# The scalings of z and x2 moved from VectorE to GpSimd in a one-core decoder layer

## The chip, the cores and the metric

The kernel runs on one core of a Trainium2 chip. The metric is the device time in microseconds of one execution; smaller is better.

## The reference, cut to what matters

One decoder layer works on x of 2 x 512 tokens by 128 features: linear attention, cross-attention to a context of 77 tokens, and a mixture of eight experts (two per token) with a shared expert. Each of the three stages is a residual with a layer norm, and the cross-attention normalises its own input once more:

```python
def _layernorm(x, axis=-1, eps=1e-05):
    m = jnp.mean(x, axis=axis, keepdims=True)
    v = jnp.var(x, axis=axis, keepdims=True)
    return (x - m) / jnp.sqrt(v + eps)
...
x = _layernorm(x + _L0_attn_ref(x, ...), axis=-1)
x = _layernorm(x + _L0_xattn_ref(x, ctx_768, ...), axis=-1)
x = _layernorm(x + _L0_ffn_ref(x, ...), axis=-1)
```

In the kernel z is the normalised input of the cross-attention (both norms before it folded into one factor), and x2 is the output of the second norm: each is (r - mean) times a reciprocal deviation.

## The kernel before, in words

The 1024 tokens are eight tiles of 128 tokens on the 128 partitions. A tile goes through linear attention (step i), cross-attention (step i+1) and the experts (steps i+2 and i+3), so three or four tiles are in work at a time. Each engine has a function `step(i)` that lists its pieces in a fixed order, `at(lag, piece)` calling the piece for tile i - lag; an engine takes its pieces strictly in that order, and semaphores tie the engines together. Preparation of the context and the weights is woven into the first steps.

The pieces that matter here, for a tile t:

- VectorE `norm1(t)` (line 1091) makes r1 and its mean and variance mv1; GpSimd `rsqrt1(t)` (line 420) makes rstd1 from it by two small additions or products and a power; VectorE `scale_z(t)` (line 1102, instruction L1106) makes z; TensorE `turn_z(t)` (L801) transposes it into bank b0; ScalarE copies it out twice (`xn_full` L571, `xn_round` L576, the second rounded); GpSimd `xn_rest(t)` (L437) makes the rest xnT_low. TensorE `scores(t, 0)` waits for xnT_low before its first product (G_high with xnT_high).
- VectorE `norm2(t)` (L1125 and on) makes r2 and mv2; GpSimd `rsqrt2(t)` (L450, L452) makes rstd2; VectorE `scale_x2(t)` (L1133) makes x2; TensorE `turn_x2(t)` (L848) transposes it; ScalarE copies it out (L599, L604); GpSimd `x2_rest(t)` (L464) makes x2T_low; TensorE `up(t, 0)` waits for that.
- On TensorE the order around them is `turn_z`, `up 6, 7, 8`, `turn_x2(t)`, `scores(t+1, 0)`, `down 1`, `logits(t)`, `turn_hidden 3`, `prefix(t+2, 0)`, `scores(t+1, 1)` and so on.
- On GpSimd the order is `outer` twice (L402, kv), `rsqrt2(t)`, `xn_rest(t+1)`, `outer_rest` (L407, kv_low), `x2_rest(t)`, ..., and at the end of the step `rsqrt1`. `prefix(t+2, 0)` on TensorE waits for the first kv_low.

z has one buffer, r1, rstd1 and x2 have two, r2, mv1 and mv2 one each. These lines tie TensorE to GpSimd after the second norm:

```python
def scores(t, g):
    h0, h1 = HEADS[g]
    if g == 0:
        if is_first(t):
            prepared(pe, split)
        pe.wait_ge(xn_low_ready, nth(t))
```

## Time and profile before

| what | value |
|---|---|
| time, median of 3 runs | 204.06 us |
| the three runs | 197.35, 204.06, 208.17 us |
| profiled execution: its own time | 197.11 us |
| profiled execution: span from first to last instruction | 195.4 us |
| busy: TensorE, its weight loads, VectorE, ScalarE, GpSimd | 180.4, 159.6, 141.2, 125.3, 114.1 us |
| one turn of the middle of the run | 18.28 us |

A busy share is an average over the run. In the middle of the run the same pattern repeats from tile to tile, and the window from 96.73 to 115.02 us is one such turn: it is the place to ask which wait ends last. Times in a timeline count from the start of the span. Records of neighbouring instructions on one engine overlap a little, as a pipelined engine starts the next before the last has ended.

### The profile page before, as it was taken

What the parts mean: (1) busy time and instruction counts of PE and PEld (TensorE: products, weight loads), DVE (VectorE), ACT (ScalarE), POOL (GpSimd) and SP (SyncE); (2) the same over time, 40 slices, a digit from 0 to 9 for tenths busy, and PEclk for the clock granted to TensorE, in tenths of its full rate; (3) what the DMA queues carried; (4) which work ended last, traced back from release to release, by engine and by line L of the source; (5) the groups of instructions that cost most, each with busy time, mean ns of one, the idle gap of its engine ahead of it and who ended that gap; (6) DMA issues with size and microseconds to landing.
All of it is one profiled execution on the core that took longest, in us unless ns stands there. A gap on an engine that the chain in (4) does not pass through costs nothing.

```text
span 195.4 us, 3863 instructions
## 1 busy us (share of the span) xinstructions
PE 180.4 (92%) x1188; PEld 159.6 (82%) x1188; DVE 141.2 (72%) x482; ACT 125.3 (64%) x500; POOL 114.1 (58%) x203
## 2 busy tenths in 40 slices
PE   6899989886989999999999999999999999999691
PEld 6797778774869889989899899889898888987580
DVE  2865763965896798599679977986898586575642
ACT  2238336966875897589559947975897479354240
POOL 3629868588859657774786588558657424130101
PEclk9999999999799999999999999999999999999999
DMA  4996000000000000000000000000000000000000
GB/s 116 337 412 265 3 15 0 2 18 1 0 0 17 0 2 0 18 0 0 3 27 0 2 18 27 0 0 5 13 2 3 15 0 0 3 13 0 0 13 13
DMA packets 3787, 6.67 MB, mean 34 GB/s; under 512 B 555, under 2 KB 2552, under 8 KB 3768
## 3 DMA queue, kind: packets, MB, share of 16 engines
q1 hardware_dynamic: 3624, 6.42, 9.5%
q8 instruction: 9, 0.15, 0.3%
q14 instruction: 10, 0.08, 0.1%
q10 hardware_dynamic: 144, 0.02, 0.1%
HBM read 5.91 MB, written 0.52 MB: 33 GB/s over the span
## 4 chain that ended last, share of the span: by engine, by line
PE 79%; DVE 8%; ACT 4%; DMA 4%; issue 2%; POOL 1%; SPq 1%; POOLq 0%; DVEq 0%
PE c L688 23%; PE b L688 18%; PE y L688 14%; PE c L884 6%; PE aS L688 5%; PE b L829 5%; PE aM L688 5%; DMA wv_sb<-in_wv 4%; ACT probs L584 2%; PE b L848 1%; DVE hid L1172 1%; DVE o_in L1076 1%; SPq L310 1%; ACT hT L621 1%; ACT th L613 1%
## 5 line engine op out<-in xcount | busy, mean ns | idle before, releaser
L584 ACT ACTIVATE probs<-b,top 128x77 f32<-128x77 f32 x128 | 40.2, 350 | 0.8 <-DVE top L1114 0.8
L445 POOL TENSOR_TENSOR probs<-probs,rden 128x462 f32<-128x462 f32 (+1 forms) x24 | 21.0, 875 | 24.1 <-DVE rden L1120 24.1
L688 PE MATMUL y<-wdown_sb,hT 128*128 128x128 f32 x224 | 32.9, 278 | 0.0
L621 ACT COPY hT<-c 128x384 f32<-128x384 f32 (+1 forms) x40 | 18.7, 467 | 21.1 <-PE c L884 21.1
L688 PEld LDWEIGHTS y<-wdown_sb,hT 128*128 128x128 f32 x224 | 29.8, 191 | 1.5
L584 ACT ACTIVATION_READ_ACCUMULATOR probs<-b,top 128x1 f32 x128 | 29.5, 232 | 0.0
L688 PE MATMUL c<-wup_high,x2T_high 128*128 128x384 f32 x72 | 28.2, 392 | 1.2 <-ACT hT L621 1.0
L613 ACT ACTIVATE th<-c 128x192 f32<-128x192 f32 x72 | 25.2, 352 | 6.4 <-PE c L688 5.7
L1164 DVE SCALAR_TENSOR_TENSOR act_g<-th,c 128x192 f32<-128x192 f32 x72 | 23.4, 341 | 6.5 <-ACT th L613 6.4
L688 PE MATMUL c<-wup_low,x2T_high 128*128 128x384 f32 x72 | 24.5, 340 | 0.0
L688 PE MATMUL c<-wup_high,x2T_low 128*128 128x384 f32 x72 | 24.4, 339 | 0.0
L1172 DVE SCALAR_TENSOR_TENSOR hid<-act_g,comb,c 128x192 f32<-128x192 f32 x64 | 24.1, 407 | 0.4
L884 PE MATMUL c<-ident,hid 128*128 128x128 f32 x112 | 19.3, 277 | 2.8 <-DVE hid L1172 2.8
L407 POOL TENSOR_TENSOR kv_low<-kv,kv_high 128x512 fp32r<-128x512 f32 x16 | 20.5, 1282 | 0.6 <-ACT kv_high L551 0.6
L402 POOL TENSOR_TENSOR kv<-phi,v 128x512 f32<-128x512 f32 x16 | 17.0, 1086 | 4.7 <-DVE phi L1061 4.2
L688 PE MATMUL b<-VW,PT 128*128 128x128 f32 x160 | 19.2, 275 | 0.0
L688 PEld LDWEIGHTS b<-VW,PT 128*128 128x128 f32 x160 | 18.6, 192 | 0.0
L688 PEld LDWEIGHTS c<-wup_high,x2T_high 128*128 128x128 f32 x72 | 14.0, 194 | 5.4 <-ACT hT L621 4.4
L884 PEld LDWEIGHTS c<-ident,hid 128*128 128x128 f32 x112 | 13.5, 143 | 4.4 <-DVE hid L1172 4.0
L1114 DVE TENSOR_REDUCE top<-b 128x6 f32<-128x462 f32 (+1 forms) x24 | 13.9, 578 | 3.8 <-PE b L688 3.8
L551 ACT CAST kv_high<-kv 128x512 fp32r<-128x512 f32 x16 | 10.0, 626 | 8.8 <-POOL kv L402 8.8
L829 PE MATMUL b<-ident,probs 128*128 128x128 f32 x80 | 13.3, 281 | 1.0 <-POOL probs L445 1.0
(171 smaller groups left out, 406.1 us busy)
## 6 DMA issues: line engine op xcount, KB each, us to landing
wup_sb<-in_wup SPq DMA_DIRECT2D x3, 576.0 KB, 10.0
wdown_sb<-in_wdown SPq DMA_DIRECT2D x1, 896.0 KB, 12.6
q_sb<-in_q SPq DMA_DIRECT2D x1, 581.0 KB, 6.1
wo_sb<-in_wo SPq DMA_DIRECT2D x1, 512.0 KB, 7.6
x_sb<-in_x SPq DMA_DIRECT2D x1, 512.0 KB, 8.4
out<-out_sb SPq DMA_DIRECT2D x8, 64.0 KB, 1.6
xTt<-in_xT SPq DMA_DIRECT2D x7, 64.0 KB, 2.5
k_sb<-in_k SPq DMA_DIRECT2D x1, 384.8 KB, 4.9
```

Of the source, the lines that this page charges most:

```text
L402: pool.tensor_tensor(kv[:, halves(j), :, :], k_, v_, ALU.mult).then_inc(kv_ready, 1)
L407: pool.tensor_tensor(kv_low[:, j, :], kv[:, halves(j), :, :].rearrange("p h e d -> p (h e d)"), kv_high[:, j, :].bitcast(F32), ALU.subtrac ...
L445: pool.tensor_tensor(w, w, rden[:, h0:h1].unsqueeze(2).to_broadcast([P, h1 - h0, S]), ALU.mult).then_inc(p_ready, 1)
L584: last = act.activation(probs[:, h * S:(h + 1) * S], (b0, b1, b0)[g][:, (h - h0) * S:(h - h0 + 1) * S], ACT.Exp, bias=top[:, h:h + 1], acc ...
L613: act.activation(th[:, e % 3, :], c[e % 3][:, 0:HALF], ACT.Tanh, scale=0.5).then_inc(th_ready, 1)
L621: act.copy(hT[:, p, 0:w], c[2 * p % 3][:, 0:w]).then_inc(hT_ready, 1)
L688: return pe.matmul(ps, lhsT, rhs, start=start, stop=stop)
L829: last = pe.transpose((b1, b0, b1)[g][:, (j - j0) * P:(j - j0 + 1) * P], probs[:, j * P:(j + 1) * P], ident[:, :])
L884: last = pe.transpose(c[2 * p % 3][0:w, j * P:(j + 1) * P], hid[:, p, j * P:j * P + w], ident[:, :])
L1114: dve.tensor_reduce(top[:, h0:h1], ps, X, ALU.max, negate=True).then_inc(max_ready, 1)
L1164: dve.scalar_tensor_tensor(act_g[:, e % 3, :], th[:, e % 3, :], 1.0, c[e % 3][:, 0:HALF], ALU.add, ALU.mult).then_inc(gated_ready, 1)
L1172: dve.scalar_tensor_tensor(hid[:, e // 2, e % 2 * HALF:(e % 2 + 1) * HALF], act_g[:, e % 3, :], comb[:, e:e + 1] if e < E else 0.5, c[e % ...
```

## The change

The two scalings become GpSimd instructions. `scale_z(t)` stands right behind `rsqrt1(t)`, `scale_x2(t)` right behind `rsqrt2(t)`. VectorE, which no longer makes them, waits where it reuses or reads their buffers: `norm1` for the z before, `norm2` for the x2 before, `norm3` for its x2. The orders, which the functions `step` made, are written out as one list for each engine; but for the moved pieces each list is the order of before.

```diff
@@ gpsimd
+            def scale_z(t):
+
+                pool.wait_ge(rstd1_ready, nth(t))
+                wait_before(pool, zT_done, t)
+                pool.tensor_scalar(z[:, :], r1[:, t % 2, :], mv1[:, 0:1], rstd1[:, t % 2, 1:2], ALU.subtract,
+                                   ALU.mult).then_inc(z_ready, 1)
...
+            def scale_x2(t):
+
+                pool.wait_ge(rstd2_ready, nth(t))
+                if t > 1:
+                    pool.wait_ge(r3_ready, t - 1)
+                    pool.wait_ge(x2T_done, t - 1)
+                pool.tensor_scalar(x2[:, t % 2, :], r2[:, :], mv2[:, 0:1], rstd2[:, 0:1], ALU.subtract,
+                                   ALU.mult).then_inc(x2_ready, 1)
...
+            scale_z(4); outer(5, 0); outer(5, 1); rsqrt2(3); scale_x2(3); xn_rest(4); outer_rest(5, 0); x2_rest(3)
@@ vector, norm1
+                wait_before(dve, z_ready, t)
                 dve.wait_ge(proj_done, nth(t))
@@ vector
-            def scale_z(t):
-
-                dve.wait_ge(rstd1_ready, nth(t))
-                wait_before(dve, zT_done, t)
-                dve.tensor_scalar(z[:, :], r1[:, t % 2, :], mv1[:, 0:1], rstd1[:, t % 2, 1:2], ALU.subtract,
-                                  ALU.mult).then_inc(z_ready, 1)
-
@@ vector, norm2
                 dve.wait_ge(xa_done, nth(t))
+                wait_before(dve, x2_ready, t)
...
-            def scale_x2(t):
-                dve.wait_ge(rstd2_ready, nth(t))
-                if t > 1:
-                    dve.wait_ge(r3_ready, t - 1)
-                dve.tensor_scalar(x2[:, t % 2, :], r2[:, :], mv2[:, 0:1], rstd2[:, 0:1], ALU.subtract,
-                                  ALU.mult).then_inc(x2_ready, 1)
@@ vector, norm3
+                dve.wait_ge(x2_ready, nth(t))
                 dve.wait_ge(down_done, nth(t, PAIRS - 1, PAIRS))
```

On GpSimd, the end of one step and the start of the next in the middle of the run, before:

```order
L431 TENSOR_TENSOR rstd1<-var1,minus_half 128x2 [waits r2_ready,var1_link]
L402 TENSOR_TENSOR kv<-phi,v 128x512 [waits v_ready,phi_ready]
L402 TENSOR_TENSOR kv<-phi,v 128x512
L450 TENSOR_TENSOR var2<-mv2,var_eps 128x1 [waits var2_ready]
L452 TENSOR_TENSOR rstd2<-var2,minus_half 128x1 [waits var2_link]
L437 TENSOR_TENSOR xnT_low<-xnT,xnT_high 128x128 [waits xn_high_ready]
L407 TENSOR_TENSOR kv_low<-kv,kv_high 128x512 [waits kv_high_ready]
```

The same place after the change (line numbers are those of the changed kernel):

```order
L410 TENSOR_TENSOR rstd1<-var1,minus_half 128x2 [waits r2_ready,var1_link]
L431 TENSOR_SCALAR z<-r1,mv1,rstd1 128x128 [waits zT_done,rstd1_ready]
L381 TENSOR_TENSOR kv<-phi,v 128x512 [waits v_ready,phi_ready]
L381 TENSOR_TENSOR kv<-phi,v 128x512
L436 TENSOR_TENSOR var2<-mv2,var_eps 128x1 [waits var2_ready]
L438 TENSOR_TENSOR rstd2<-var2,minus_half 128x1 [waits var2_link]
L446 TENSOR_SCALAR x2<-r2,mv2,rstd2 128x128 [waits x2T_done,r3_ready,rstd2_ready]
L416 TENSOR_TENSOR xnT_low<-xnT,xnT_high 128x128 [waits xn_high_ready]
L386 TENSOR_TENSOR kv_low<-kv,kv_high 128x512 [waits kv_high_ready]
```

z now stands ahead of the two kv, and x2 ahead of xnT_low and the first kv_low. On VectorE, around the second norm, before:

```order
L1172 SCALAR_TENSOR_TENSOR hid<-act_g,comb,c2 128x192 [waits gated_ready]
L1106 TENSOR_SCALAR z<-r1,mv1,rstd1 128x128 [waits zT_done,rstd1_ready]
L1125 SCALAR_TENSOR_TENSOR r2<-r1,rstd1,b0 128x128 [waits xa_done]
...
L1186 TENSOR_SCALAR out_sb<-r3,mv3,rstd3 128x128 [waits stored,rstd3_ready]
L1133 TENSOR_SCALAR x2<-r2,mv2,rstd2 128x128 [waits r3_ready,rstd2_ready]
L1164 SCALAR_TENSOR_TENSOR act_g<-th,c0 128x192 [waits th_ready]
```

And after the change:

```order
L1099 SCALAR_TENSOR_TENSOR hid<-act_g,comb,c2 128x192 [waits gated_ready]
L1059 SCALAR_TENSOR_TENSOR r2<-r1,rstd1,b0 128x128 [waits x2_ready,xa_done]
...
L1114 TENSOR_SCALAR out_sb<-r3,mv3,rstd3 128x128 [waits stored,rstd3_ready]
L1091 SCALAR_TENSOR_TENSOR act_g<-th,c0 128x192 [waits th_ready]
```

The gating of experts 6 and 7 (act_g) no longer stands behind x2's wait for the power. TensorE, ScalarE and the queue of SyncE keep their order and waits.

Of the kernel before, what the change touches and what calls it, by code (L numbers as in the profile page):

```python
# [24 lines left out]
ALU = mybir.AluOpType  # L25
# [33 lines left out]
def nth(t, k=0, n=1):  # L59

    return n * t + (k + 1)
# [10 lines left out]


def turns(i):


    def at(lag, piece, *args):
        t = i - lag
        if 0 <= t < TILES:
            piece(t, *args)  # L80

    def once(step, piece, *args):
        if i == step:
            piece(*args)
    return at, once


def steps(step, first, lag):


    for i in range(first, TILES + lag):
        step(i)


def decoder_layer(nc, x, xT, first, ctx, decay, k, q, wv, wo, wup, wdown, out):
    with ExitStack() as stack:
# [243 lines left out]
        def _(pool):  # L340
# [133 lines left out]
            def step(i):  # L474
                at, once = turns(i)
                at(0, outer, 0)
                at(0, outer, 1)
                at(2, rsqrt2)
                at(1, xn_rest)
                at(0, outer_rest, 0)  # L480
                at(2, x2_rest)
                once(1, wup_rest, 4)
                at(2, experts_above)
                once(-2, rsqrt_context)
                at(0, outer_rest, 1)
                once(0, wup_rest, 0)
                once(0, wup_rest, 1)
                once(2, wup_rest, 6)
                once(2, wup_rest, 7)
                once(0, wup_rest, 2)  # L490
                once(-3, first_constants)
                once(1, wup_rest, 5)
                at(1, normalise, 0)
                at(1, normalise, 1)
                at(1, normalise, 2)
                once(-1, more_constants)
                at(0, update_state)
                at(3, rsqrt3)
                once(2, wup_rest, 8)
                once(0, wup_rest, 3)  # L500
                at(0, rsqrt1)

            steps(step, -3, 3)

        @block.scalar
        def _(act):
# [115 lines left out]

            def step(i):
                at, once = turns(i)
                at(0, keep_v)
                once(0, prep_copy, 6)
                at(3, tanh, 5)
                at(0, outer_round, 0)
                at(3, keep_hidden, 2)
                at(1, xn_full)  # L630
                at(1, xn_round)
                once(-1, prep_copy, 4)
                once(0, round_causal)
                at(3, tanh, 6)
                once(1, prep_copy, 14)
                at(3, tanh, 7)
                at(2, x2_full)
                at(2, x2_round)
                at(0, keep_q)
                once(1, prep_copy, 16)  # L640
                once(2, wup_round, 7)
                at(3, tanh, 8)
                once(0, prep_copy, 7)
                once(-4, keep_context)
                at(0, outer_round, 1)
                at(3, keep_hidden, 3)
                at(2, exp_logits)
                once(0, wup_round, 0)
                at(1, exps, 0)
                at(2, tanh, 0)  # L650
                once(0, wup_round, 1)
                once(-2, prep_copy, 2)
                once(0, prep_copy, 8)
                at(2, tanh, 1)
                at(3, keep_hidden, 4)
                once(0, wup_round, 2)
                at(1, exps, 1)
                once(0, prep_copy, 9)
                at(2, tanh, 2)
                at(2, keep_hidden, 0)  # L660
                once(0, prep_copy, 10)
                once(-3, prep_copy, 0)
                at(1, exps, 2)
                once(1, prep_copy, 18)
                at(2, tanh, 3)
                once(0, wup_round, 3)
                once(0, wup_round, 4)
                at(1, keep_probs, 0)
                once(1, wup_round, 6)
                at(0, keep_o)  # L670
                once(1, prep_copy, 20)
                once(0, wup_round, 5)
                once(2, wup_round, 8)
                once(0, prep_copy, 11)
                once(0, prep_copy, 12)
                at(2, tanh, 4)
                at(2, keep_hidden, 1)
                once(1, prep_copy, 22)
                at(1, keep_probs, 1)
                at(1, keep_probs, 2)  # L680
                once(-5, exp_decay)

            steps(step, -5, 3)

        @block.tensor
        def _(pe):
# [213 lines left out]

            def step(i):
                at, once = turns(i)
                at(0, qkv)
                once(1, prepare, 13)
                once(-2, prepare, 3)
                at(2, attend, False)
                at(2, attend, True)
                once(1, prepare, 14)
                once(0, prepare, 5)
                once(0, prepare, 6)  # L910
                at(3, turn_hidden, 2)
                at(0, turn_q)
                at(1, turn_z)
                at(3, up, 6)
                at(3, up, 7)
                once(1, prepare, 15)
                once(1, prepare, 16)
                at(3, up, 8)
                once(-4, turn_context)
                at(2, turn_x2)  # L920
                once(0, prepare, 7)
                at(1, scores, 0)
                once(-1, prepare, 4)
                once(0, prepare, 8)
                once(1, prepare, 17)
                at(3, down, 1)
                at(2, logits)
                at(3, turn_hidden, 3)
                at(0, prefix, 0)
                at(1, scores, 1)  # L930
                once(-3, prepare, 2)
                once(1, prepare, 18)
                once(0, prepare, 9)
                at(3, down, 2)
                at(2, up, 0)
                at(2, up, 1)
                once(1, prepare, 19)
                at(3, turn_hidden, 4)
                at(0, prefix, 1)
                at(2, up, 2)  # L940
                once(0, prepare, 10)
                once(-4, prepare, 0)
                at(1, scores, 2)
                at(2, turn_hidden, 0)
                at(3, down, 3)
                once(1, prepare, 20)
                at(0, earlier_tiles)
                once(1, prepare, 21)
                once(0, prepare, 11)
                once(-4, prepare, 1)  # L950
                at(1, turn_probs, 0)
                at(2, up, 3)
                at(2, up, 4)
                at(1, turn_probs, 1)
                once(0, prepare, 12)
                at(0, turn_o)
                at(3, down, 4)
                once(1, prepare, 22)
                at(1, turn_probs, 2)
                at(2, turn_hidden, 1)  # L960
                at(0, proj)
                at(2, down, 0)
                at(2, up, 5)

            steps(step, -4, 3)

        @block.vector
        def _(dve):
# [153 lines left out]
            def norm2(t):  # L1122

                dve.wait_ge(xa_done, nth(t))
# [166 lines left out]
```

## Rows read from the trace of the kernel before

**Rows 1.** The page, busy time of the engines (us, share of the span, instructions).

```profile
PE 180.4 (92%) x1188; PEld 159.6 (82%) x1188; DVE 141.2 (72%) x482; ACT 125.3 (64%) x500; POOL 114.1 (58%) x203
```

**Rows 2.** The page, the chain that ended last, by engine.

```profile
PE 79%; DVE 8%; ACT 4%; DMA 4%; issue 2%; POOL 1%; SPq 1%; POOLq 0%; DVEq 0%
```

**Rows 3.** The waits, whole run: us in total, times, longest.

```profile
PEld b L848 <- DVE x L1133: 4.0, 8, 1.7
```

**Rows 4.** GpSimd's timeline, one turn: start us, us, engine, line, operation [idle before].

```profile
97.09 0.70 POOL L431 TENSOR_TENSOR rstd<-var,minus_half 128x2 f32<-128x2 f32 x1
97.92 2.14 POOL L402 TENSOR_TENSOR kv<-phi,v 128x512 f32<-128x512 f32 x2
100.63 0.21 POOL L450 TENSOR_TENSOR var<-mv,var_eps 128x1 f32<-128x1 f32 x1 [0.57 <-DVE mv L1056]
100.92 0.54 POOL L452 TENSOR_TENSOR rstd<-var,minus_half 128x1 f32<-128x1 f32 x1
101.42 0.46 POOL L437 TENSOR_TENSOR xnT_low<-xnT,xnT_high 128x128 fp32r<-128x128 f32 x1
```

**Rows 5.** VectorE's timeline, the same turn.

```profile
98.79 0.34 DVE L1106 TENSOR_SCALAR z<-r,mv,rstd 128x128 f32<-128x128 f32 x1
101.50 0.47 DVE L1133 TENSOR_SCALAR x<-r,mv,rstd 128x128 f32<-128x128 f32 x1 [0.70 <-POOL rstd L452]
```

**Rows 6.** TensorE's timeline (products), the same turn.

```profile
102.02 0.33 PE L848 MATMUL b<-ident,x 128*128 128x128 f32 x1
102.11 0.46 PE L688 MATMUL b<-G_high,xnT_high 128*128 128x462 f32 x1
```

**Rows 7.** Groups of instructions: busy us, mean ns of one | idle before, what ended it.

```profile
L417 POOL TENSOR_TENSOR state<-state_t,keep 128x128 f32<-128x128 f32 x8 | 3.2, 399 | 0.6
L415 POOL TENSOR_TENSOR state_t<-state_t,state 128x128 f32<-128x128 f32 x8 | 3.6, 455 | 0.6
L352 POOL TENSOR_SCALAR_AFFINE_SELECT ident<-ident 128x128 f32<-128x128 f32 x1 | 0.3, 292 | 0.2 <-POOL ident L351 0.2
L1106 DVE TENSOR_SCALAR z<-r,mv,rstd 128x128 f32<-128x128 f32 x8 | 4.2, 526 | 0.4 <-POOL rstd L431 0.4
L1133 DVE TENSOR_SCALAR x<-r,mv,rstd 128x128 f32<-128x128 f32 x8 | 3.6, 453 | 6.1 <-POOL rstd L452 6.1
```

**Rows 8.** ScalarE's timeline, the same turn: first and last copy of hidden values behind scores.

```profile
104.19 0.48 ACT L621 COPY hT<-c 128x384 f32<-128x384 f32 x1 [0.36 <-PE c L884]
...
107.22 0.37 ACT L621 COPY hT<-c 128x256 f32<-128x256 f32 x1
```

**Rows 9.** TensorE's weight loads, the same turn, the longest idle time behind scores.

```profile
107.64 0.19 PEld L688 LDWEIGHTS c<-wup_high,x2T_high 128*128 128x128 f32 x1 [0.43 <-ACT hT L621]
```

**Rows 10.** GpSimd's timeline at the first x2 (tile 0).

```profile
42.37 0.71 POOL L431 TENSOR_TENSOR rstd<-var,minus_half 128x2 f32<-128x2 f32 x1
43.04 2.10 POOL L402 TENSOR_TENSOR kv<-phi,v 128x512 f32<-128x512 f32 x2
45.48 0.19 POOL L450 TENSOR_TENSOR var<-mv,var_eps 128x1 f32<-128x1 f32 x1 [0.34 <-DVE mv L1056]
45.74 0.55 POOL L452 TENSOR_TENSOR rstd<-var,minus_half 128x1 f32<-128x1 f32 x1
46.26 0.45 POOL L437 TENSOR_TENSOR xnT_low<-xnT,xnT_high 128x128 fp32r<-128x128 f32 x1
46.67 1.28 POOL L407 TENSOR_TENSOR kv_low<-kv,kv_high 128x512 fp32r<-128x512 f32 x1
```

**Rows 11.** TensorE's timeline at the first x2, the first prefix product of tile 2.

```profile
48.00 0.73 PE L688 MATMUL aS<-kv_high,causal_r 128*128 128x512 f32 x1
```

**Rows 12.** VectorE's timeline, the z of tile 1.

```profile
43.12 1.08 DVE L1106 TENSOR_SCALAR z<-r,mv,rstd 128x128 f32<-128x128 f32 x1 [0.42 <-POOL rstd L431]
```

**Rows 13.** GpSimd's timeline at the last x2 (tile 7).

```profile
172.39 0.54 POOL L452 TENSOR_TENSOR rstd<-var,minus_half 128x1 f32<-128x1 f32 x1
```

**Rows 14.** TensorE's timeline at the last x2 (tile 7).

```profile
173.37 0.33 PE L848 MATMUL b<-ident,x 128*128 128x128 f32 x1
```

More of the change, by code:

```diff
@@ L899, in down @@
                 last.then_inc(down_done, 1)
[L901 to L963, printed above, removed]
@@ L965, in _ @@
-            steps(step, -4, 3)
+            turn_context(); prepare(0); prepare(1); prepare(2); prepare(3); prepare(4); qkv(0); prepare(5); prepare(6)
+            turn_q(0); prepare(7); prepare(8); prefix(0, 0); prepare(9); prefix(0, 1); prepare(10); earlier_tiles(0)
+            prepare(11); prepare(12); turn_o(0); proj(0); qkv(1); prepare(13); prepare(14); turn_q(1); turn_z(0)
+            prepare(15); prepare(16); scores(0, 0); prepare(17); prefix(1, 0); scores(0, 1); prepare(18); prepare(19)
@@ new lines, in _ @@
+            invert(0, 1); sum_d(1); add_earlier(1); invert(0, 2); over_denominator(1); prep_copy(21); norm1(1)
+            phi_qk(2); norm2(0); maximum(1, 0); rank_experts(0); weighted_prefix(2, 0); maximum(1, 1)
+            choose_experts(0); invert(1, 0); gate_g(0, 0); gate_g(0, 1); hidden(0, 0); hidden(0, 1)
+            weighted_prefix(2, 1); maximum(1, 2); invert(1, 1); sum_d(2); gate_g(0, 2); add_earlier(2); invert(1, 2)
+            over_denominator(2); gate_g(0, 3); hidden(0, 2); hidden(0, 3); gate_g(0, 4); norm1(2); phi_qk(3)
@@ new lines, in _ @@
+            hidden(0, 4); gate_g(0, 5); hidden(0, 5); norm2(1); gate_g(0, 6); gate_g(0, 7); hidden(0, 6); hidden(0, 7)
+            maximum(2, 0); gate_g(0, 8); rank_experts(1); hidden(0, 8); weighted_prefix(3, 0); maximum(2, 1)
+            choose_experts(1); invert(2, 0); gate_g(1, 0); gate_g(1, 1); hidden(1, 0); hidden(1, 1)
+            weighted_prefix(3, 1); maximum(2, 2); invert(2, 1); sum_d(3); gate_g(1, 2); add_earlier(3); invert(2, 2)
+            over_denominator(3); gate_g(1, 3); hidden(1, 2); hidden(1, 3); norm3(0); gate_g(1, 4); norm1(3); phi_qk(4)
@@ new lines, in _ @@
+            hidden(1, 4); gate_g(1, 5); hidden(1, 5); norm2(2); result(0); gate_g(1, 6); gate_g(1, 7); hidden(1, 6)
+            hidden(1, 7); maximum(3, 0); gate_g(1, 8); rank_experts(2); hidden(1, 8); weighted_prefix(4, 0)
+            maximum(3, 1); choose_experts(2); invert(3, 0); gate_g(2, 0); gate_g(2, 1); hidden(2, 0); hidden(2, 1)
+            weighted_prefix(4, 1); maximum(3, 2); invert(3, 1); sum_d(4); gate_g(2, 2); add_earlier(4); invert(3, 2)
+            over_denominator(4); gate_g(2, 3); hidden(2, 2); hidden(2, 3); norm3(1); gate_g(2, 4); norm1(4); phi_qk(5)
@@ new lines, in _ @@
+            hidden(2, 4); gate_g(2, 5); hidden(2, 5); norm2(3); result(1); gate_g(2, 6); gate_g(2, 7); hidden(2, 6)
+            hidden(2, 7); maximum(4, 0); gate_g(2, 8); rank_experts(3); hidden(2, 8); weighted_prefix(5, 0)
+            maximum(4, 1); choose_experts(3); invert(4, 0); gate_g(3, 0); gate_g(3, 1); hidden(3, 0); hidden(3, 1)
+            weighted_prefix(5, 1); maximum(4, 2); invert(4, 1); sum_d(5); gate_g(3, 2); add_earlier(5); invert(4, 2)
+            over_denominator(5); gate_g(3, 3); hidden(3, 2); hidden(3, 3); norm3(2); gate_g(3, 4); norm1(5); phi_qk(6)
@@ new lines, in _ @@
+            hidden(3, 4); gate_g(3, 5); hidden(3, 5); norm2(4); result(2); gate_g(3, 6); gate_g(3, 7); hidden(3, 6)
+            hidden(3, 7); maximum(5, 0); gate_g(3, 8); rank_experts(4); hidden(3, 8); weighted_prefix(6, 0)
+            maximum(5, 1); choose_experts(4); invert(5, 0); gate_g(4, 0); gate_g(4, 1); hidden(4, 0); hidden(4, 1)
+            weighted_prefix(6, 1); maximum(5, 2); invert(5, 1); sum_d(6); gate_g(4, 2); add_earlier(6); invert(5, 2)
+            over_denominator(6); gate_g(4, 3); hidden(4, 2); hidden(4, 3); norm3(3); gate_g(4, 4); norm1(6); phi_qk(7)
@@ new lines, in _ @@
+            hidden(4, 4); gate_g(4, 5); hidden(4, 5); norm2(5); result(3); gate_g(4, 6); gate_g(4, 7); hidden(4, 6)
+            hidden(4, 7); maximum(6, 0); gate_g(4, 8); rank_experts(5); hidden(4, 8); weighted_prefix(7, 0)
+            maximum(6, 1); choose_experts(5); invert(6, 0); gate_g(5, 0); gate_g(5, 1); hidden(5, 0); hidden(5, 1)
+            weighted_prefix(7, 1); maximum(6, 2); invert(6, 1); sum_d(7); gate_g(5, 2); add_earlier(7); invert(6, 2)
+            over_denominator(7); gate_g(5, 3); hidden(5, 2); hidden(5, 3); norm3(4); gate_g(5, 4); norm1(7)
@@ new lines, in _ @@
+            hidden(5, 4); gate_g(5, 5); hidden(5, 5); norm2(6); result(4); gate_g(5, 6); gate_g(5, 7); hidden(5, 6)
+            hidden(5, 7); maximum(7, 0); gate_g(5, 8); rank_experts(6); hidden(5, 8); maximum(7, 1); choose_experts(6)
+            invert(7, 0); gate_g(6, 0); gate_g(6, 1); hidden(6, 0); hidden(6, 1); maximum(7, 2); invert(7, 1)
+            gate_g(6, 2); invert(7, 2); gate_g(6, 3); hidden(6, 2); hidden(6, 3); norm3(5); gate_g(6, 4); hidden(6, 4)
+            gate_g(6, 5); hidden(6, 5); norm2(7); result(5); gate_g(6, 6); gate_g(6, 7); hidden(6, 6); hidden(6, 7)
```

265 lines of the change are left out of this document (104 added, 161 removed).

## The prediction

> **What bounds the kernel now.** I read the busy times first [rows 1]: TensorE is busy 92% of the span, and the next engine, VectorE, 72%. Then the chain that ended last [rows 2]: TensorE holds 79% of it, VectorE 8%, GpSimd 1%. So the end is set by TensorE's row of products and by the places where that row stands still. The waits name the place that this change touches [rows 3]: eight times, 4.0 us in all, TensorE's weight load for the transpose of x2 waits for VectorE's x2.
>
> The timelines of one turn show how that wait comes about. GpSimd ends the power for rstd2 at 100.92 + 0.54 = 101.46 [rows 4]; VectorE starts x2 at 101.50 and ends it at 101.97 [rows 5]; TensorE transposes at 102.02, and right behind it, at 102.11, the first product of scores starts [rows 6]. That product also needs xnT_low, which GpSimd made while VectorE was busy with x2: from 101.42 to 101.88 [rows 4]. It was there 0.23 us early. This is what the reader is to see: x2 and xnT_low ran side by side on two engines, and TensorE needs both within 0.1 us.
>
> **The change part by part.** Sixteen instructions leave VectorE: eight z and eight x2, 4.2 + 3.6 = 7.8 us of its busy time [rows 7]. They come onto GpSimd in the places that the orders show: z between rstd1 and kv, x2 between rstd2 and xnT_low. No transfer moves, no queue is passed.
>
> *What one costs on GpSimd (D).* The trace has no scaling by two columns on GpSimd. The nearest row is the product of 128x128 with one column spread over it, 0.40 us (L417) [rows 7]. Below it lies the mask of 128x128, one input and no column, 0.29 us (L352); as the upper end I take the subtraction and the product as two passes, one like the sum of two full tiles (L415) and one like L417, 0.455 + 0.399 = 0.86 us. I take D = 0.40, as its operands (one full tile, columns beside it) are most like those, and keep 0.29 and 0.86 for the range.
>
> The Trainium skill (GPSIMD Engine Reference, Engine selection) holds GpSimd about twice as slow as VectorE for two-input elementwise work and roughly at line rate for one input. This trace has no row that decides which of the two a scaling by two columns is; by the second the sum would be that of the lower end, by the first that of the slower rival below.
>
> *A dependent instruction on GpSimd* starts 0.08 us after the one that it waits for (var ends 100.84, rstd2 starts 100.92) [rows 4]; where it needn't wait, it starts 0.04 us before the end of the one ahead (101.42 against 101.46). From VectorE's end to TensorE's start are 0.05 us (101.97, 102.02) [rows 5, 6]; I use 0.05 for GpSimd to TensorE too.
>
> *x2 in one turn.* rstd2 ends 101.46, x2 runs 101.54 to 101.94, TensorE can transpose at 101.99: 0.03 us earlier than before. But xnT_low is queued behind x2: it runs 101.90 to 102.36, and scores can start at 102.41 in place of 102.11, which is 0.30 us later. In general D - 0.10. This is the wait that takes the place of the one removed. Six turns (tiles 1 to 6) have both pieces in this order: 6 x 0.30 = 1.80 us.
>
> *Does it go through to the end?* Behind scores TensorE stands still longest at 107.64, for 0.43 us, until ScalarE has copied hidden values [rows 9]. If ScalarE kept its old time, the 0.30 us would vanish there. But the copy in question, at 107.22, ends a row of ScalarE's work that begins at 104.19, and that first copy itself waited 0.36 us for a TensorE transpose that stands behind scores [rows 8]; ScalarE's timeline shows no idle time between the two. So ScalarE shifts with TensorE, and the wait at 107.64 stays as long as it was. The same holds for VectorE: its maximum stands behind scores. I let all of it through.
>
> *z in one turn.* rstd1 ends 97.79, z runs 97.87 to 98.27 in place of 98.79 to 99.13 on VectorE [rows 4, 5]; z isn't waited for in either. Behind it the two kv start at 98.23 in place of 97.92, 0.31 us later. Behind them GpSimd was idle 0.57 us before var2 [rows 4], which covers this until D = 0.66; beyond that each of some five turns pays the excess too. Cost at D = 0.40: nothing, and the cover is that idle time.
>
> *Tile 0* has less cover. rstd1 ends at 43.08; z runs to 43.56, kv starts 43.52 in place of 43.04, 0.48 later, against 0.34 of idle time: var2, and with it rstd2, come 0.14 later (rstd2 ends 46.43) [rows 10]. x2 runs 46.51 to 46.91, xnT_low starts 46.87 in place of 46.26. The first kv_low behind it moves by the same 0.61, from its end at 47.95 to 48.56, and here TensorE does wait for it: the prefix product started at 48.00, 0.05 behind it [rows 11]. So tile 0 costs 0.61 us, in general 2D - 0.19.
>
> *Tile 7* has no xnT_low behind x2. rstd2 ends 172.93 [rows 13], x2 173.41, transpose 173.46 in place of 173.37 [rows 14]: 0.09 us, in general D - 0.31.
>
> *VectorE's relief.* In a turn z leaves a place ahead of r2, where VectorE waits for TensorE anyway, and x2 leaves one ahead of the gating, whose maximum behind it waits for scores; scores come later. The z of tile 1, which took 1.08 us beside kv [rows 12] and not 0.34, is no loss that can be won back either: the work behind it waited for TensorE. I count nothing; the cover is that TensorE, not VectorE, is what ends last. The new waits of norm1, norm2 and norm3 look back at a scaling that ended long before; queued behind them would be VectorE's whole row, but they cost nothing.
>
> *Sum.* 0.61 + 1.80 + 0.09 = 2.50 us (9D - 1.10). The profiled execution took 197.11 us, span 195.4: 197.11 + 2.50 = 199.6 us, 1.3% more. At D = 0.29 it is 198.6. At D = 0.86 it is 6.64 plus five turns with 0.20 of uncovered z, 7.6 us: 204.8. The profiled execution lies at the low end of the runs shown (197.35 to 208.17, median 204.06); the median with 2.5 us on it would be 206.6. My time is for an execution like the profiled one, and the range reaches up for that spread. About 2% is what a measurement of this kernel can tell from no change.
>
> **The rivals.**
>
> 1. *The scaling on GpSimd is dear, and xnT_low pays: slower.* The same mechanism decides by its price. 2% of 197.11 is 3.94 us, reached at D = 0.56. For it: a GpSimd product of 128x512 takes 1.07 us (2.14 for two) and a 128x128 difference 0.46 [rows 4], and two operations with two columns may be more than one with one. Against it: the nearest row is 0.40. At twice VectorE's 0.34, D = 0.69: 9 x 0.69 - 1.10 + 5 x 0.03 = 5.3 us, 202.4 us. The Trainium skill's rule for two inputs (GPSIMD Engine Reference, Engine selection) would be this case.
>
> 2. *The shift is absorbed: same.* TensorE's idle time at 107.64 (0.43 us) swallows the 0.30 of each turn. For it: the idle time is there, and large enough. Against it: the ScalarE row above. Left would be tiles 0 and 7: 197.11 + 0.70 = 197.8 us.
>
> 3. *The short handover wins: faster.* A stop at VectorE less, x2 comes earlier, and VectorE's 7.8 us help. For it: 4.0 us of TensorE's waiting are put down to x2 [rows 3]. At best (D = 0.29) x2 is transposed at 101.88 in place of 102.02: eight times 0.14, 1.1 us, 196.0 us. Against it: scores would have to find xnT_low, which stands behind x2 in the order; this can't be without another order.
>
> **How the numbers follow.** Forecast (D from 0.29 to 0.56, all of it passed on, 198.6 to 201.1): 0.55. Rival 1: 0.26. Rival 2: 0.12. Rival 3: 0.07, of which 0.03 by over 2%, were there a gain that I don't see. So faster 0.03, same 0.55 + 0.12 + 0.04 = 0.71, slower 0.26. The range runs from 197.0, which takes in rival 2, to 207.0, which takes in D = 0.86 and the median of the runs with the forecast on it; rival 3 and the far ends are left out.
>
> **What would show it.** Right: in the changed profile GpSimd's z and x2 take about 0.40 us each; xnT_low starts at x2's end; TensorE's wait for xnT_low, which no view of before shows, stands at scores with some 0.3 us in each of six turns; the turn grows from 18.28 to about 18.6 us; VectorE's busy time falls by near 8 us with no gain. Wrong: a turn of 18.28 us or less, or scores that don't wait; a D far from 0.40 shifts the sum by nine times the difference.

## The result and the profile after

The changed kernel took 216.11 us in the median of four executions (214.18 to 217.08), the kernel before 200.7 us in the same comparison: ratio 1.093 [1.084, 1.102]. Timed again with more executions it took 207.53 us in the median against 200.85 us, ratio 1.039 [1.029, 1.048]. Both ratios compare only the executions near the fastest of each kernel, so they are not the ratios of the medians. It is slower in both. All four executions of the first comparison had a mean granted clock of 0.93 to 0.94 of TensorE's upper level, against 0.98 in the profile of the second timing: the profile shows a start-up in which TensorE was granted its lower level (1.2 GHz in place of 2.4) for longer. So the second ratio is the nearer one to what the change costs by itself; the windows and the second timing below show the difference.

First the page of the kernel after: the busy times, and the chain that ended last, by engine. They answer to [rows 1] and [rows 2].

```profile
PE 193.0 (90%) x1188; PEld 168.7 (79%) x1188; DVE 135.9 (63%) x466; ACT 124.1 (58%) x500; POOL 126.4 (59%) x219
...
PE 55%; POOL 20%; DVE 11%; DMA 4%; issue 4%; ACT 3%; SPq 1%; POOLq 1%; DVEq 0%
```

GpSimd's share of the chain went from 1% to 20%. Its busy time grew by 12.3 us, near the sixteen scalings (2 x 6.4 us, below). VectorE's fell by 5.3 us; the two groups that left it had 7.8 us [rows 7]. The times of all its groups, added up, fell by 7.3 us (159.0 to 151.7); its records overlap, and busy time counts an overlap once.

The waits of the whole run, in place of [rows 3]: us in total, times, longest.

```profile
PEld b L810 <- POOL x L446: 7.7, 8, 2.7
...
PEld b L650 <- POOL xnT_low L416: 2.0, 7, 0.3
```

TensorE's wait for x2 nearly doubled, from 4.0 to 7.7 us, and a second wait stands behind it, for xnT_low, up to 0.3 us in each of seven turns. The groups of GpSimd show the price of one scaling:

```profile
L446 POOL TENSOR_SCALAR x<-r,mv,rstd 128x128 f32<-128x128 f32 x8 | 6.4, 797 | 0.8
L431 POOL TENSOR_SCALAR z<-r,mv,rstd 128x128 f32<-128x128 f32 x8 | 6.4, 797 | 0.8
```

Both take 0.80 us. VectorE's z of the steady turn took 0.34, its x2 0.47 [rows 5]. The Trainium skill (GPSIMD Engine Reference, Engine selection) puts GpSimd at about half of VectorE's speed for two-input work and near its rate for one input. A scaling has one full input and two columns; 0.80 against z's 0.34 is 2.3 times, so here the first half of that rule is the nearer one. x2's 0.47 is a poor measure for it: there x2 ended just behind the GpSimd instruction beside it, as the last experiment shows.

GpSimd's timeline of one turn, in place of [rows 4], and TensorE's products of the same turn, in place of [rows 6]:

```profile
112.34 0.70 POOL L410 TENSOR_TENSOR rstd<-var,minus_half 128x2 f32<-128x2 f32 x1
113.14 0.80 POOL L431 TENSOR_SCALAR z<-r,mv,rstd 128x128 f32<-128x128 f32 x1
113.91 2.09 POOL L381 TENSOR_TENSOR kv<-phi,v 128x512 f32<-128x512 f32 x2
115.96 0.18 POOL L436 TENSOR_TENSOR var<-mv,var_eps 128x1 f32<-128x1 f32 x1
116.23 0.56 POOL L438 TENSOR_TENSOR rstd<-var,minus_half 128x1 f32<-128x1 f32 x1
116.89 0.80 POOL L446 TENSOR_SCALAR x<-r,mv,rstd 128x128 f32<-128x128 f32 x1
117.65 0.46 POOL L416 TENSOR_TENSOR xnT_low<-xnT,xnT_high 128x128 fp32r<-128x128 f32 x1
```

```profile
117.74 0.33 PE L810 MATMUL b<-ident,x 128*128 128x128 f32 x1 [0.36 <-POOL x L446]
118.16 0.48 PE L650 MATMUL b<-G_high,xnT_high 128*128 128x462 f32 x1
```

Read these together. The idle 0.57 us ahead of var2 [rows 4] is gone: z has used it up and more, and var2 starts as kv ends. From rstd1 to xnT_low GpSimd's row has no gap over 0.1 us. x2 ends at 117.69, xnT_low at 118.11; the transpose starts 0.05 us behind the one and scores 0.05 us behind the other. The start of scores has moved from 0.09 behind the transpose to 0.42 behind it.

The chain of waits shows the same row as the path. This is the chain through one turn of the kernel after, in its second timing (start us, us, what):

```profile
100.99 0.70 POOL rstd L410
...
101.79 0.80 POOL z L431
102.59 2.06 POOL kv L381 x2
104.65 0.15 POOL var L436
...
104.88 0.56 POOL rstd L438
...
105.54 0.80 POOL x L446
106.34 0.43 POOL xnT_low L416
...
106.81 0.90 PE b L650 x3
```

**The length of a turn.** The distance between TensorE's transposes of x2 measures the change with little disturbance, since behind the first turn TensorE ran at its upper granted level in all these executions. The starts of the transposes, from TensorE's timelines:

| kernel | first x2 | first turn | four steady turns | last two turns | behind the last |
|---|---|---|---|---|---|
| before | 46.85 | 18.59 | 18.30 18.28 18.29 18.28 | 17.62 17.16 | 22.01 |
| after | 59.62 | 19.80 | 19.17 19.15 19.17 19.19 | 18.40 18.05 | 22.01 |
| after, second timing | 47.87 | 20.22 | 19.16 19.14 19.16 19.14 | 18.40 18.06 | 21.99 |

A steady turn grew by 0.87 us in both. Between the profile of before (span 195.4) and that of the second timing (203.1) lie 7.76 us: 1.02 at the first x2, 1.63 in the first turn, 3.45 in the four steady ones, 0.78 and 0.90 in the last two, nothing behind.

Not all of the 1.63 is the change's. Over its first turn TensorE was granted 0.91 of the upper level in the profile of before and 0.83 in that of the second timing. Where the whole turn had the upper level, the kernel after took 18.65 us for it (the run with more products in the start-up, below), and two versions with the steady turn of before took 17.62 and 17.64 (z_split and x2_centred, below). So at the upper level the first turn grew by some 1.0 us, and some 0.6 of the 7.76 us is the clock. That leaves an estimate of 7.1 us for the change.

In the profiled execution of the first comparison 11.75 us more lie ahead of the first x2. The windows of the kernel after show them (the columns behind the engines are the granted clock, as a share of the upper level, the DMA share and GB/s):

```profile
10.00:20.00 10.00, 9.49 (x46) 8.53 (x45) 3.94 (x9) 2.89 (x7) 2.49 (x3) 0.69 0.93 361
...
30.00:40.00 10.00, 10.00 (x35) 8.17 (x34) 2.15 (x5) 2.27 (x6) 6.54 (x9) 0.50 0.03 7
40.00:50.00 10.00, 9.88 (x44) 8.09 (x42) 4.94 (x10) 5.64 (x31) 3.73 (x4) 0.65 0.00 1
```

From 30 to 40 us TensorE was busy all the time at 0.50 of its upper level (1.2 GHz in place of 2.4) and did 35 products. In the profile of the second timing the same stretch had the upper level and 59 products:

```profile
30.00:40.00 10.00, 9.20 (x59) 7.48 (x58) 7.18 (x15) 8.41 (x41) 7.45 (x8) 1.00 0.00 1
```

The first of the three windows also has a lower clock (0.69) and a busier DMA, 0.93 against 0.80 in the second timing. How the 11.75 us divide between the two is not separated here.

### The profile page after: what moved, and what is told of

Read it like the earlier page. It is cut to its first block, busy times and chain, and to the rows that moved or that the text cites. A ratio compares the mean times of both kernels' runs of the same rounds, so it can differ in the third digit from the quotient of the medians.

```text
span 214.6 us, 3872 instructions
## 1 busy us (share of the span) xinstructions
PE 193.0 (90%) x1188; PEld 168.7 (79%) x1188; DVE 135.9 (63%) x466; ACT 124.1 (58%) x500; POOL 126.4 (59%) x219
## 4 chain that ended last, share of the span: by engine, by line
PE 55%; POOL 20%; DVE 11%; DMA 4%; issue 4%; ACT 3%; SPq 1%; POOLq 1%; DVEq 0%
PE c L650 16%; PE b L650 12%; PE y L650 12%; POOL kv L381 6%; PE aS L650 4%; DMA wv_sb<-in_wv 4%; PE c L846 4%; PE b L791 3%; POOL x L446 3%; POOL z L431 2%; POOL rstd L438 2%; PE aM L650 2%; POOL rstd L410 2%; DVE stat L992 2%; DVE hid L1099 1%
## 5 line engine op out<-in xcount | busy, mean ns | idle before, releaser
L606 ACT COPY hT<-c 128x384 f32<-128x384 f32 (+1 forms) x40 | 18.6, 466 | 21.9 <-PE c L846 21.9
L650 PEld LDWEIGHTS b<-VW,PT 128*128 128x128 f32 x160 | 18.6, 192 | 0.0
```

The costliest lines, as they stand in the source:

```text
L606: act.copy(hT[:, p, 0:w], c[2 * p % 3][:, 0:w]).then_inc(hT_ready, 1)
L650: return pe.matmul(ps, lhsT, rhs, start=start, stop=stop)
```

## The experiments

**The same kernel, timed again.** No edit.

> The changed kernel once more, nothing edited. Theory A (two things are added: the scalings cost some 7 us at 0.80 us each on GpSimd, and some 12 us of the profiled execution are a late first load and a low TensorE clock in the start-up, which differ from run to run and are not the change): some of its runs fall to about 204 us, and the runs spread by several us, as those of the kernel before do (197 to 208). Theory B (the change itself lengthens the start-up): all runs stay at 214 to 217 us while the kernel before, run beside it, stays at 197 to 208.

It took 207.53 us in the median (204.87 to 217.69), the kernel before 200.85 (196.28 to 210.34). The steady turn stayed at 19.15, the start-up didn't stay: the first x2 came at 47.87 us in place of 59.62. Three of the six executions took 204.87 to 206.4 us, the others 208.66, 214.44 and 217.69. So the longer turns come with the change, and most of what the first comparison had on top does not come with every execution of it. The kernel before had long executions beside them too, up to 210.34.

**More products in the start-up.** Six products with the identity between the transpose of the context and the first preparation products, in the kernel after and in the kernel before:

```diff
                 last.then_inc(cT_done, 1)
+                keep_clock(6)
```

> The changed kernel with six more identity products on TensorE between the transpose of the context and the first preparation product, where TensorE waited 1.8 us for ScalarE and the clock fell afterwards. Theory A: with that gap filled the granted clock of the start-up stays high, and the time falls to some 204 to 206 us. Theory B: the time stays above 212 us.

> The kernel before with the same six products. Theory A: its runs lie close together at about 197 to 198.5 us (up to 0.8 us lost to the products where the load is early, the runs of 204 and 208 us gone), so that the changed kernel with the fill is 3 to 4% above it. Theory B: about 197 to 208 us as before, and the changed kernel with the fill is still 8 to 9% above it.

The kernel after took 212.5 us in the median (204.47 to 213.15; ratio to the kernel before 1.034 [1.025, 1.043]), the kernel before with the same products 198.47 (197.18 to 206.7; ratio 1.002 [0.997, 1.007]). Four of the six executions of the one took 212.3 us or more at a mean granted clock of 0.95, six of the fourteen of the other 204.25 or more at 0.94 to 0.95. In the profile of each, both from these long executions, the lower level still stood over 20 us of the start-up: the stretch from 30 to 40 us had 0.50 of the upper level. The theory that this filling keeps the clock up fell. What sets it in one execution and not in the next is open.

**One part alone.** z on GpSimd with x2 on VectorE, and the other way round (the queue order, the wait of `norm1` or of `norm2` and `norm3` as in the change, for that part only).

```diff
 z alone, GpSimd:
+                at(1, scale_z)
                 at(0, outer, 0)
 x2 alone, GpSimd:
                 at(2, rsqrt2)
+                at(2, scale_x2)
                 at(1, xn_rest)
```

> Only z on GpSimd, x2 stays on VectorE. Theory A (the price is paid where TensorE waits for x2 and xnT_low; z is covered by GpSimd's idle time of 0.57 us but for the 0.14 us by which 0.80 exceeds it): 0.14 us in each of five turns and 0.54 in tile 0, 1.2 us in all, some 0.6% over the kernel before. Theory B (a scaling on GpSimd costs its full excess over VectorE wherever it stands, so z pays half of the 3.9%): some 3.7 us, 1.9%.

> Only x2 on GpSimd, z stays on VectorE. Theory A: 6 x 0.70 + 0.87 in tile 0 + 0.49 in tile 7 = 5.6 us, 2.8% over the kernel before, four to five times what z alone costs. Theory B: some 3.7 us, 1.9%, as z alone.

Steady turn with z alone 18.48 us (+0.20), with x2 alone 19.06 (+0.78); together 19.15 (+0.87). The time was 1.035 [1.025, 1.045] and 1.030 [1.024, 1.036] of before. For z that is more than either theory gave, and by these times the two can't be ranked, as their start-ups differ: the profiled execution of z alone had 0.74 of the upper level over its first 20 us, where the profile of before had all of it. With x2 alone two executions had a granted clock of 1.00 throughout and took 202.29 and 202.43 us, 6.1 and 6.2 above the 196.22 of before at 0.998; theory A had 5.6. The turns can be ranked. GpSimd in the turn of z alone:

```profile
103.87 0.80 POOL L458 TENSOR_SCALAR z<-r,mv,rstd 128x128 f32<-128x128 f32 x1
104.64 2.09 POOL L402 TENSOR_TENSOR kv<-phi,v 128x512 f32<-128x512 f32 x2
106.69 0.19 POOL L450 TENSOR_TENSOR var<-mv,var_eps 128x1 f32<-128x1 f32 x1
```

and with x2 alone:

```profile
108.58 2.14 POOL L402 TENSOR_TENSOR kv<-phi,v 128x512 f32<-128x512 f32 x2
111.28 0.21 POOL L450 TENSOR_TENSOR var<-mv,var_eps 128x1 f32<-128x1 f32 x1 [0.57 <-DVE mv L1066]
111.58 0.54 POOL L452 TENSOR_TENSOR rstd<-var,minus_half 128x1 f32<-128x1 f32 x1
112.22 0.80 POOL L460 TENSOR_SCALAR x<-r,mv,rstd 128x128 f32<-128x128 f32 x1
112.98 0.46 POOL L437 TENSOR_TENSOR xnT_low<-xnT,xnT_high 128x128 fp32r<-128x128 f32 x1
```

The same 0.80 us cost four times as much in the one place as in the other. Where 0.57 us of idle time stood behind it, most of z vanished in it; x2 has none behind it, only xnT_low, for which TensorE waits.

z exceeds its cover by 0.14 us and cost 0.20. The rows of the same turn of z alone show most of the rest:

```profile
106.95 0.56 POOL L452 TENSOR_TENSOR rstd<-var,minus_half 128x1 f32<-128x1 f32 x1
...
107.53 0.46 POOL L437 TENSOR_TENSOR xnT_low<-xnT,xnT_high 128x128 fp32r<-128x128 f32 x1
107.55 0.52 DVE L1135 TENSOR_SCALAR x<-r,mv,rstd 128x128 f32<-128x128 f32 x1 [0.74 <-POOL rstd L452]
```

xnT_low started 0.02 us behind the power's end, where it had started 0.04 ahead of it [rows 4], and VectorE's x2 beside it took 0.52 in place of 0.47: it ended 0.56 behind the power, 0.05 more than before. Apart the two scalings cost 0.98 us a turn, 0.11 more than together; the rows account for about half of that, this 0.05, which has no place once x2 stands on GpSimd. The rest is not explained.

**x2 behind xnT_low.** Both scalings on GpSimd, but x2 after xnT_low, and on TensorE scores of the next tile ahead of the transpose of x2; the second swap also by itself in the kernel before.

```diff
 GpSimd:
                 at(2, rsqrt2)
                 at(1, xn_rest)
+                at(2, scale_x2)
 TensorE:
-                at(2, turn_x2)
                 at(1, scores, 0)
+                at(2, turn_x2)
```

> Both scalings on GpSimd, but x2 stands behind xnT_low in GpSimd's order, and TensorE takes scores(t+1, 0) ahead of the transpose of x2(t). Theory A (what costs is that xnT_low is queued behind x2): scores no longer wait for x2, whose 0.80 us lie beside the 0.7 us of scores; the turn is 18.28 to 18.6 us and the time 1 to 1.5% over the kernel before. Theory B (what costs is that x2 itself comes later from GpSimd): the turn stays near 19.0 us and the time 3 to 4% over.

> The kernel before with TensorE's scores(t+1, 0) ahead of the transpose of x2(t) and nothing else. Theory A: scores start when xnT_low is there, some 0.1 to 0.3 us earlier in a turn, and x2 comes during scores: 0.5 to 1% faster than the kernel before. If the copies of x2 and the logits behind them then end last, no change.

With both swaps the steady turn took 18.67 us in place of 19.15, a little above the 18.6 that theory A allowed. TensorE's swap alone made the turn of before 0.11 longer (18.39), against my expectation of a gain; why is open. So the two scalings cost 0.28 us in this order, of which z alone had cost 0.20. The times were 1.047 [1.023, 1.072] and, with the swap alone, 1.008 [0.990, 1.025] of before, over differing start-ups. The rows of GpSimd and TensorE show why the turn is shorter:

```profile
130.94 0.46 POOL L437 TENSOR_TENSOR xnT_low<-xnT,xnT_high 128x128 fp32r<-128x128 f32 x1
131.38 0.80 POOL L467 TENSOR_SCALAR x<-r,mv,rstd 128x128 f32<-128x128 f32 x1
```

```profile
131.45 0.47 PE L706 MATMUL b<-G_high,xnT_high 128*128 128x462 f32 x1
...
132.23 0.14 PEld L866 LDWEIGHTS b<-ident,x 128*128 128x128 f32 x1 [0.28 <-POOL x L467]
132.24 0.33 PE L866 MATMUL b<-ident,x 128*128 128x128 f32 x1
```

Scores start behind xnT_low, and x2's 0.80 us lie beside their three products. Not quite all of it: the weight load of the transpose waits for x2, which ends at 132.18. The transpose starts 0.27 us behind the last product of scores, with the swap alone 0.21 behind it, so x2 still costs 0.06, and z's 0.20 with it make up nearly all of the 0.28. x2's price is that of its place; but this order is still slower than before.

**What 0.80 us consists of.** Eight instructions behind the last one of GpSimd's row in the kernel before, each into a tile that nothing reads.

```diff
+    pool.tensor_scalar(p_two_col, r3, m, s_, ALU.subtract, ALU.mult)
+    pool.tensor_scalar(p_one_col, r3, s_, None, ALU.mult)
+    pool.tensor_scalar(p_two_imm, r3, 0.5, 2.0, ALU.subtract, ALU.mult)
+    pool.tensor_scalar(p_one_imm, r3, 2.0, None, ALU.mult)
+    pool.tensor_scalar(p_half, r3[:, 0:64], m, s_, ALU.subtract, ALU.mult)
+    pool.tensor_scalar(p_four, x_sb[:, 0:4, :], m, s_, ALU.subtract, ALU.mult)
+    pool.tensor_tensor(p_bcast, r3, s_.to_broadcast([P, D]), ALU.mult)
+    pool.tensor_tensor(p_two_in, r3, causal, ALU.mult)
```

> The kernel before, with eight instructions more behind the last instruction of GpSimd's row, each into a tile that nothing reads, so that only their own durations count. They stand for the question why one scaling took 0.80 us on GpSimd, where 0.40 had been taken. Theory A: a scaling is one pass over its 128 columns for each of its two operations, whatever the operands are: both-operation forms 0.80 us with operand columns (p_two_col) and with constants (p_two_imm), one-operation forms about 0.40 (p_one_col, p_one_imm, as p_bcast 0.40), p_half (64 columns, two operations) about 0.42, p_four (512 columns) about 3.1. Theory B: the operand columns are what is dear: p_two_imm about 0.40, p_one_col about 0.60. Theory C: a charge for each instruction of this form: p_half 0.65 or more, p_four under 2.

```profile
L491 POOL TENSOR_SCALAR p_four<-x_sb,mv,rstd 128x512 f32<-128x512 f32 x1 | 2.1, 2067 | 0.0
L486 POOL TENSOR_SCALAR p_two_col<-r,mv,rstd 128x128 f32<-128x128 f32 x1 | 0.9, 867 | 0.1
L488 POOL TENSOR_SCALAR p_two_imm<-r 128x128 f32<-128x128 f32 x1 | 0.6, 648 | 0.0
L487 POOL TENSOR_SCALAR p_one_col<-r,rstd 128x128 f32<-128x128 f32 x1 | 0.6, 605 | 0.0
L490 POOL TENSOR_SCALAR p_half<-r,mv,rstd 128x64 f32<-128x64 f32 x1 | 0.6, 583 | 0.0
L489 POOL TENSOR_SCALAR p_one_imm<-r 128x128 f32<-128x128 f32 x1 | 0.5, 532 | 0.0
...
L493 POOL TENSOR_TENSOR p_bcast<-r,rstd 128x128 f32<-128x128 f32 x1 | 0.4, 395 | 0.0
```

None of the three theories fits by itself. Half the columns cost 0.58 us, four times the columns 2.07: about 3.3 ns a column ((2067 - 583) / 448) on top of some 0.37 us for the instruction (583 - 64 x 3.3); for 128 columns that gives 0.79. The sixteen scalings of the changed kernel took 0.797; the same form took 0.867 in this run, so the fit is rough. One operation less saves 0.12 us with constants and 0.26 with columns (0.19 against the 0.797), not half. The row that I had taken as the nearest, a product with one column spread over it in the two-tile form (p_bcast, 0.40), takes a third less than the same product in the form of the scaling (p_one_col, 0.61). Each form ran once, so a difference of a few hundredths says nothing.

**Half a scaling.** VectorE subtracts the mean right behind its statistics, beside GpSimd's power, and GpSimd makes only the product, in the form that takes 0.40 us: for both scalings (split), and for z alone with x2 on VectorE (z_split).

```diff
 VectorE, behind var2_ready:
+    dve.tensor_scalar(xc, r2, mv2[:, 0:1], None, ALU.subtract)
 GpSimd, scale_x2:
-    pool.tensor_scalar(x2, r2, mv2[:, 0:1], rstd2[:, 0:1], ALU.subtract, ALU.mult)
+    pool.tensor_tensor(x2, xc, rstd2[:, 0:1].to_broadcast([P, D]), ALU.mult)
```

> Both scalings on GpSimd with half of their work: VectorE subtracts the mean right behind its statistics, beside the power, and GpSimd only multiplies by the reciprocal deviation, in the form of the product that takes 0.40 us (D = 0.40, the value that the prediction took). Theory A (the prediction's path is right and its D was too small): x2 adds D - 0.10 = 0.30 a turn and z stays within the 0.57 us that GpSimd idled, so a steady turn takes 18.55 to 18.65 us, against 18.28 before and 19.16 with whole scalings; the time is 1 to 2% above before. Theory B (what costs is one instruction more in the chain on GpSimd and its two handovers, not its length): 19.0 us or more. Theory C (the longer work of VectorE takes the place): VectorE's two added subtractions of about 0.3 us each show as a wait ended by VectorE, 18.9 or more.

> Only z goes to GpSimd, with half of its work (VectorE subtracts the mean beside the power, GpSimd multiplies, 0.40 us); x2 stays on VectorE. Theory A (the idle 0.57 us ahead of var2 covers z until D is 0.66): a steady turn stays at 18.28 to 18.35 us, GpSimd idles about 0.2 ahead of var2. The whole z, 0.80 us, took 18.48. Theory B (z's length stands on the path from the first hundredth, the cover is none): 18.28 plus half of the 0.20 that the whole z cost or more, 18.38 to 18.6.

Steady turns of 18.60 and 18.28 us. GpSimd in the turn of split:

```profile
108.72 0.40 POOL L462 TENSOR_TENSOR z<-zc,rstd 128x128 f32<-128x128 f32 x1
109.08 2.09 POOL L405 TENSOR_TENSOR kv<-phi,v 128x512 f32<-128x512 f32 x2
111.44 0.19 POOL L453 TENSOR_TENSOR var<-mv,var_eps 128x1 f32<-128x1 f32 x1 [0.27 <-DVE mv L1079]
111.71 0.54 POOL L455 TENSOR_TENSOR rstd<-var,minus_half 128x1 f32<-128x1 f32 x1
112.33 0.40 POOL L472 TENSOR_TENSOR x<-xc,rstd 128x128 f32<-128x128 f32 x1
112.69 0.46 POOL L440 TENSOR_TENSOR xnT_low<-xnT,xnT_high 128x128 fp32r<-128x128 f32 x1
```

This is the turn that the prediction described: at 0.40 us z leaves 0.27 us of idle time ahead of var2, and x2 adds 0.31. z alone at 0.40 costs nothing, at 0.80 it cost 0.20. The time of split was 209.27 us in the median (199.65 to 210.67), three of its four executions with the longer low-clock start-up, so only its turns are used; z_split took 196.49 in its one execution. Neither has a turn shorter than before's, so neither gains by it.

**A shorter x2 on VectorE.** The kernel before with only the subtraction drawn ahead of the power.

```diff
 norm2, behind var2_ready:
+    dve.tensor_scalar(xc, r2, mv2[:, 0:1], None, ALU.subtract)
 scale_x2:
-    dve.tensor_scalar(x2, r2, mv2[:, 0:1], rstd2[:, 0:1], ALU.subtract, ALU.mult)
+    dve.tensor_scalar(x2, xc, rstd2[:, 0:1], None, ALU.mult)
```

> The kernel before, with x2 cut in two on VectorE itself: the subtraction of the mean right behind the statistics, beside GpSimd's power, and behind the power only the product with the reciprocal deviation. No work is moved to GpSimd. Theory A (a steady turn holds x2's own length, 0.47 us in the row of before, so a shorter x2 shortens the turn by as much): with a one-operation product of 0.27 to 0.40 us a steady turn of 18.08 to 18.22 us. Theory B (x2's length is not what the turn holds, or the product takes as long as the whole scaling): 18.26 to 18.35. Theory C (the added subtraction pushes result(t) and with it x2 back on VectorE): above 18.4.

The steady turn was 18.27 us and the time 200.63 in its one execution, against 201.19 for the kernel before in one beside it: theory B. Behind the power the product alone took as long as the whole scaling had.

```profile
103.96 0.31 DVE L1131 TENSOR_SCALAR xc<-r,mv 128x128 f32<-128x128 f32 x1
...
104.78 0.46 POOL L439 TENSOR_TENSOR xnT_low<-xnT,xnT_high 128x128 fp32r<-128x128 f32 x1
104.85 0.47 DVE L1138 TENSOR_SCALAR x<-xc,rstd 128x128 f32<-128x128 f32 x1 [0.31 <-POOL rstd L454]
```

So this says nothing on whether a shorter x2 would shorten the turn: x2 didn't get shorter. The rows show what it ended with. It ended at 105.32, 0.08 us behind the end of xnT_low on GpSimd; in the kernel before it ended at 101.97, 0.09 behind xnT_low's end [rows 4, 5]. The same distance, 0.07 to 0.09, stands in all seven turns of each of the seven profiles in which VectorE makes x2, whether x2 took 0.46 or 0.52. In tile 7, where no xnT_low stands beside it, x2 took 0.35, and the product alone 0.29. So on VectorE x2 was ready just behind xnT_low, however early it started or however little it had to do; the prediction had read the two as merely side by side. No run moved xnT_low away from x2 in the steady turn, so what joins the two is not shown.

## Why the prediction was wrong

**The step that failed is the term D**, the cost of one scaling on GpSimd. I bounded it by 0.29 and 0.86 us and took 0.40, as its row had most alike operands. It was 0.797, near the upper end, in all sixteen. The likeness of operands was the wrong measure: the row was of another instruction form and of one operation. By the eight instructions above, the form alone takes a product from 0.40 to 0.61, and the second operation takes it to 0.80 (0.87 behind the row). Rival 1 had named the two operations as a reason for a dear scaling.

**The sum at the measured D.** The prediction's formula gives 9 x 0.797 - 1.10 = 6.07 us, and for z beyond its cover (0.797 - 0.66 = 0.14) in five turns 0.7 more: 6.8 us, 203.9 us in all. The ratio of the second timing, 1.039 of 197.11 us, is 204.7; the two profiles differ by 7.76, of which some 7.1 are left when the clock of the first turn is taken out. The first rival, the dear scaling, is what came, at a higher price than the 0.69 that it was given.

**x2 in a turn, D - 0.10.** Right: 0.70 against 0.78 with x2 alone, 0.30 against 0.31 with split. The prediction's reason, xnT_low queued behind x2, holds too: with x2 behind xnT_low most of it was gone.

**z covered until D = 0.66.** Right: nothing at 0.40, 0.20 at 0.80 where 0.14 was due. At 0.40 I had booked z at nothing; at twice that, the cover is what ran out.

**A sign that could not tell.** Among the signs of being right stood a wait for xnT_low of some 0.3 us at scores. It came, though D was double. TensorE waits for x2 first; what is left to wait at scores is the 0.42 us from x2's end to xnT_low's end less the 0.09 of the transpose, whatever D is as long as x2 comes late.

**All of it passes through.** Right: the second rival, an absorbed shift, fell. With both scalings 0.87 a turn was measured, by the formula 0.70 + 0.14 = 0.84.

**Small times.** A dependent scaling started 0.10 us behind the power (113.04 to 113.14, 116.79 to 116.89), where I used 0.08; GpSimd to TensorE took 0.05, as used. On VectorE x2 had started 0.04 behind the power (101.46 to 101.50), so the handover that the change saves was shorter than what took its place.

**Tile 0 and tile 7.** For tile 0, 2D - 0.19 = 1.40; in the second timing its first kv_low ended at 49.48, against 47.95 [rows 10], 1.53 later, of which 0.08 stood there already when rstd1 ended (43.16 against 43.08). For tile 7, D - 0.31 = 0.49; from the end of rstd2 to the transpose were 0.44 us before [rows 13, 14], and 0.95 after (191.60 to 192.55), 0.51 more.

**VectorE's relief.** Right, nothing came of it. VectorE's wait of 6.1 us for the power is gone [rows 7], but from the kernel before to the second timing its wait for ScalarE ahead of act_g grew from 6.4 to 13.0 us, and that for the scores from 3.8 to 12.2.

**The time that it was set against.** This is the second step that failed. I took the profiled execution of 197.11 us as the base and let the range reach to 207.0. With the measured D the sum, 203.9, still lies in that range; the median of 216.11 lies far above it. The executions of the first comparison had a start-up some 8 us longer than the second timing's (median 216.11 against 207.53), for which the sum had no term. It lies ahead of the first x2, while the steady turns are the same. Whether the change makes such a start-up more frequent isn't settled by these runs.

## What to carry to other kernels

When an elementwise operation moves to the engine that makes its factor, price it in its own instruction form and with all of its operations, and if no row has that form, take the dear end as the forecast or measure one instruction behind the last of a row. Then look at what is queued behind it: the same 0.80 us cost 0.20 where idle time followed and 0.78 where TensorE waited for the next in the row. Don't count on the handover that is saved: here x2 had started 0.04 us behind the power on the other engine, and started 0.10 behind it on the same one. And an engine that is idle on average can become the path as soon as one stretch of its row has no gap left.

## What the runs showed of the hardware that was not expected

A scaling of 128x128 by two columns on GpSimd took 797 ns in all sixteen places of the changed kernel, and 867 in the one behind the last instruction of the row. From 64 to 512 columns its length grew by about 3.3 ns a column, on top of some 0.37 us (an estimate from 583 and 2067 ns). The same product with one column took 395 ns in the two-tile form with the column spread over it and 605 ns in the scaling form.

On VectorE a scaling of 128x128 with one operation took 0.31 us in one place and 0.47 in another of the same turn, the latter while GpSimd's xnT_low ran; with two operations it took 0.34 and 0.47 [rows 5]. The long ones ended 0.07 to 0.09 us behind the end of xnT_low in all 49 turns that have both, and with no xnT_low beside them they took 0.29 and 0.35. The z of tile 1, which started 0.08 us behind the first kv, took 1.08 [rows 10, 12], about the length of that kv; the z of the steady turn, which started 0.87 us behind the first kv, took its 0.34 [rows 4, 5]. This fits a VectorE that is held until the GpSimd instruction beside it has ended, but apart from tile 7 no run has x2 on VectorE without that instruction, so the cause is argued and not shown.
